# One layer's attention loop on three engines: GpSimd's inverse roots ahead of the keys' low parts, ScalarE's exponential ahead of the turned MLP rows' copies, the up weights' low parts two tiles later

## The diff under test

Five things are moved; no operation is added, removed or resized, and there is no transfer among them.

1. GpSimd: `root3` comes after `weights` and before `g_low`, and is made for tile n+5 in turn n instead of n+4 (that of tile 4 ahead of the loop). `mlp_root` too comes ahead of `g_low`.
2. VectorE: `normed_low` of tile n+3 comes before `mlp_normed` and `normed`, not after them.
3. ScalarE: `mlp_columns` comes after the exponential, `g_high` and the up weights' high part, not before them.
4. The up weights' low parts ("a") go from turns 9 to 12 to turns 11 to 14.
5. The loop of GpSimd marks the last three batches instead of two, so that no root is asked for beyond tile 15.

```diff
-            out += [("T", s - 1), ("a", s - 1)] if 1 <= s <= QC else []
+            out += [("T", s - 1)] if 1 <= s <= QC else []
+            out += [("a", s - 3)] if 3 <= s <= QC + 2 else []
...
                         if k + 3 < left:
                             normed(i, k + 3)
-                        for move, t in feed(a, i, k):
-                            if move == "T":
-                                mlp_columns(0, t, bank=6)
                         if k + 2 < left:
                             weights(i, k + 2)
...
                         for move, n in feed(a, i, k):
-                            if move == "X":
+                            if move == "T":
+                                mlp_columns(0, n, bank=6)
+                            elif move == "X":
...
                             shifted(i, k + 2)
+                        if k + 3 < left and i + (k + 3) // 2 >= PARTS3:
+                            normed_low(i, k + 3)
                         for move, t in feed(a, i, k):
                             if move == "T":
                                 mlp_normed(0, t)
                         if k + 4 < left:
                             normed(i, k + 4)
-                        if k + 3 < left and i + (k + 3) // 2 >= PARTS3:
-                            normed_low(i, k + 3)
                         if k + 2 < left:
                             inverse(i, k + 2)
...
                         bias(i, k)
-                        if k + 4 < left:
-                            root3(i, k + 4)
                         if k + 2 < left:
                             weights(i, k + 2)
+                        for move, t in feed(a, i, k):
+                            if move == "N":
+                                mlp_root(0, t)
+                        if k + 5 < left:
+                            root3(i, k + 5)
                         if i + k + PARTS3 < B:
                             g_low(i + k + PARTS3, 1 - k)
...
-                            if move == "N":
-                                mlp_root(0, t)
-                            elif move == "a":
+                            if move == "a":
                                 mlp_up_low(t)
...
                     root3(0, k + 2)
                     weights(0, k)
+                root3(0, 4)
                 g_low(PARTS3, 0)
-                for i in range(B - 2):
+                for i in range(B - 3):
                     batch(i)
+                batch(B - 3, left=6)
                 batch(B - 2, left=4)
                 batch(B - 1, left=2)
```

## The program it belongs to

```python
def _layer_norm(x, scale, offset):
    mu = jnp.mean(x, axis=-1, keepdims=True)
    var = jnp.var(x, axis=-1, keepdims=True)
    return (x - mu) * jax.lax.rsqrt(var + LN_EPS) * scale + offset

def _cross_attention(q_in, kv_in, wq, bq, wk, bk, wv, bv, wo, bo, bias_k, bias_v):
    ...
    logits = jnp.einsum('bqhk,bthk->bhqt', qh, kh) / scale
    weights = jax.nn.softmax(logits, axis=-1)
    ctx = jnp.einsum('bhqt,bthk->bqhk', weights, vh).reshape(b, q_len, H * K)
    return ctx @ wo + bo

x = x + _cross_attention(_layer_norm(x, ...), xf_1, ...)
x = x + _cross_attention(_layer_norm(x, ...), xf_2, ...)
h = _layer_norm(x, ln_mlp_scale, ln_mlp_offset)
h = jax.nn.gelu(h @ w_fc1 + b_fc1, approximate=False) @ w_fc2 + b_fc2
return x + h
```

## Where the time went without the edit

| what | value |
|---|---|
| median of 3 runs | 1107.76 us (1105.26 to 1110.13) |
| profiled execution | 1105.58 us |
| its span, first to last instruction | 1103.8 us |
| mean granted TensorE clock | 0.989 |
| PE busy | 1013.5 us, 92% |
| DVE busy | 732.4 us, 66% |
| ACT busy | 624.9 us, 57% |
| POOL busy | 503.4 us, 46% |
| one exponential of a tile on ACT (L1263), mean of 32 | 1.07 us |

### Its profile

One profiled execution on the slowest core, in us unless ns is written; L12 is line 12 of the kernel. 1 busy time (PEld: TensorE's weight loads), 2 busy tenths in 40 slices (PEclk: granted clock), 3 DMA queues, 4 the chain that ended last, 5 costly groups with the idle time before them and its releaser, 6 DMA issues.

```text
span 1103.8 us, 18788 instructions
## 1 busy us (share of the span) xinstructions
PE 1013.5 (92%) x6628; PEld 765.2 (69%) x6628; DVE 732.4 (66%) x1518; ACT 624.9 (57%) x1138; POOL 503.4 (46%) x456
## 2 busy tenths in 40 slices
PE   6887879799999889999999989999999999889998
PEld 3666665466655556777688857887888678767887
DVE  5878775566677461455588876774889677764553
ACT  3777874466666663566378734443787444346543
POOL 3878775533330041112144446764444267646341
PEclk9999999999999999999999999999999999989999
DMA  9010013633332200200022300000331200000000
GB/s 301 12 31 2 1 35 100 178 95 94 95 99 62 78 28 11 68 1 20 20 79 95 106 1 1 1 1 1 96 97 58 77 1 1 1 1 1 20 29 29
DMA packets 37154, 55.97 MB, mean 51 GB/s; under 512 B 12550, under 2 KB 29510, under 8 KB 34758
## 3 DMA queue, kind: packets, MB, share of 16 engines
q1 hardware_dynamic: 34998, 54.25, 16.1%
q10 hardware_dynamic: 2064, 0.52, 0.2%
HBM read 45.34 MB, written 9.18 MB: 49 GB/s over the span
## 4 chain that ended last, share of the span: by engine, by line
PE 70%; DVE 8%; issue 6%; POOL 5%; ACT 5%; SPq 2%; DMA 2%; ACTq 0%; DVEq 0%; POOLq 0%
PE ps L918 8%; PE ps L1216 8%; PE ps L1092 8%; PE ps L988 5%; PE ps L1191 5%; PE ps L1103 4%; PE ps L1113 4%; PE ps L869 4%; PE ps L836 3%; PE ps L767 3%; PE ps L989 3%; PE ps L850 2%; ACT pT L1260 2%; ACT p L1263 1%; SPq L589 1%
## 5 line engine op out<-in xcount | busy, mean ns | idle before, releaser
L1814 DVE TENSOR_REDUCE nm<-ps 128x1 f32<-128x320 f32 x256 | 114.3, 486 | 54.7 <-PE ps L836 52.5
L1260 ACT ACTIVATE pT<-ps 128x512 f32<-128x512 f32 (+1 forms) x144 | 73.9, 563 | 119.2 <-PE ps L1207 90.7
L1216 PE MATMUL ps<-v,pT 128*128 128x256 f32 x512 | 120.4, 389 | 8.7 <-DVE xr L2095 5.6
L2336 POOL TENSOR_TENSOR wl<-bun_m,wh 128x512 fp32r<-128x512 f32 x64 | 80.5, 1262 | 100.3 <-ACT wh L1260 100.3
L1216 PEld LDWEIGHTS ps<-v,pT 128*128 128x128 f32 x512 | 95.8, 192 | 27.8 <-ACT pT L1260 10.5
L2395 POOL TENSOR_TENSOR pn<-p,sm 128x1024 f32<-128x1024 f32 x32 | 60.9, 1903 | 99.0 <-DVE sm L2084 99.0
L988 PE MATMUL ps<-wb,hid_high 128*128 128x512 f32 x256 | 96.8, 415 | 0.0
L1263 ACT ACTIVATE pT<-ps 128x512 f32<-128x512 f32 x160 | 85.3, 607 | 15.9 <-PE ps L850 15.7
L1263 ACT ACTIVATE p<-p 128x1024 f32<-128x1024 f32 (+1 forms) x64 | 68.5, 1071 | 44.9 <-DVE p L2076 42.4
L1191 PE MATMUL ps<-gs,hs 128*128 128x512 f32 x288 | 77.3, 420 | 3.1 <-DVE hs L2089 3.1
L836 PE MATMUL ps<-ks,qs 97*128 97x320 bf16 x256 | 69.4, 305 | 10.6 <-DVE nm L1814 6.3
(11 more groups left out here) (242 smaller groups left out, 2686.9 us busy)
## 6 DMA issues: line engine op xcount, KB each, us to landing
bun_m<-in_heads SPq DMA_DIRECT2D x32, 515.0 KB, 3.5
ks<-k_parts SPq DMA_DIRECT2D x48, 160.0 KB
qs<-q_parts SPq DMA_DIRECT2D x48, 128.0 KB
q_parts<-qp SPq DMA_DIRECT2D x8, 384.0 KB, 3.3
k_parts<-kp SPq DMA_DIRECT2D x8, 384.0 KB, 3.4
w<-in_w SPq DMA_DIRECT2D x2, 1024.0 KB, 4.8
xr<-in_x SPq DMA_DIRECT2D x1, 2048.0 KB, 15.9
out<-xr SPq DMA_DIRECT2D x16, 128.0 KB, 1.7
```

The source lines that it names most:

```text
L1216: last = mm(o, pT3[half][:, n, :], v3[:, bass.ds(i, 1), 4 * half + n, :], start=half == 0 and n == 0, stop=half == 1 and n == 3)
L1260: return nc.scalar.activation(o, x, ACT.Identity, bias=bias, scale=scale)
L1814: v.tensor_reduce(nm1[i % 2][:, t, h:h + 1], ps[:, u % 2, 0:KEYS1], X, ALU.max, negate=True).then_inc(D1t["maxima"].sem, 1)
L2336: g.tensor_tensor(wl3[m % 2][:, cols], bun[m % BUNS][:, cols], wh3[m % 2][:, cols].bitcast(F32), ALU.subtract).then_inc(GH["low"].sem, 1)
```

## A guess before measuring

PE was taken to set the time, so its waits were time to be had: 4.5 + 2.55 + 0.4 + 10.4 - 0.45 - 1.3 = 16.1 us off 1107.76 gave 1091.7 us, range 1086 to 1100.5.

## Timing with the edit

The kernel now needs 1.4% less time.

The changed kernel takes 1092.05 us (median of 4 runs, 1088.59 to 1096.82) against 1107.72 us (4 runs, 1105.26 to 1110.13): a ratio of 0.9862, 95% interval 0.9829 to 0.9895. The profiled execution took 1091.74 us, with a span of 1089.9 (before 1103.8) and a mean granted clock of 0.992 (0.989). The forecast was 1091.7, in a range of 1086 to 1100.5.

What follows compares the result with a forecast made beforehand.

Steps and rivals of the forecast that it cites:

- first attention, tile 15's scores: First attention: an earlier tile 4, then eleven tiles at PE's 7.65 us, bring tile 15's scores 4.5 us sooner.
- start of the second: Second attention's start: tile 4's scores come 2.55 us sooner, bounds 0.4 to 3.3.
- steady turns of the second: Second attention, tiles 4 to 11: from 7.71 to PE's 7.65 us each, a gain of 0.4 us.
- MLP's turns: Second attention, tiles 11 to 15: four tiles take 31.4 instead of 41.88 us, a gain of 10.4.
- later end: Second attention's end: a low part ahead of the bias costs 1.26, sooner weights return 0.8; net 0.45 us late.
- half clock at the end: Matmuls behind PE's last wait in the second attention run at half clock, costing 1.3 us of 0 to 1.7.
- The first rival: The shared port makes GpSimd's loop the pace: 8.0 us steady turns, 8.3 with the MLP, 1099.8 us; chance 0.15.
- PE's wait for `hs` came from VectorE's order: MLP's turns: `hs` stood behind `hnm` and `hn`, each behind a GpSimd root; moving it ahead gains 10.4 us.
- a cover of 2 us: MLP's turns: copies `xc`, now behind the exponential, are ready 2 us before PE wants them; lateness beyond costs PE.
- PE's own 7.65 plus the transposes: MLP's turns: PE's own work of 7.65 us plus 0.2 for two transposes makes 7.85 a turn.
- The second: Rival: waits only change places, PE's MLP transposes waiting for `hnm`; no change, 1106 to 1108 us; chance 0.07.
- The third: Rival: GpSimd's root waits for VectorE's variance, delaying the keys' low part; slower, 1114.7 us; chance 0.05.

Runs made afterwards that it cites:

- u_exp: The changed kernel with part 3 undone (ScalarE's copies back ahead of the exponential): 1099.30 us, ratio 0.9921 to before.
- only_12: The kernel before with parts 1, 2 and 5 alone: 1094.32 us, ratio 0.9900 to before.
- u_a_again: The changed kernel with part 4 undone (up weights' low parts back at turns 9 to 12), run once more: 1090.23 us, ratio 0.9849 to before.
- u_root: The changed kernel with parts 1 and 5 undone (GpSimd's roots back behind low part and bias): 1094.65 us, ratio 0.9879 to before.

## Looking back

### Why the prediction was right, and where not

By its own terms, in us, from the two profiles (each a difference of starts, as in the table above; the sum is that of the unrounded terms):

| term | predicted | measured |
|---|---|---|
| first attention, tile 15's scores | 4.5 | 115.40 - 110.79 = 4.6 |
| start of the second | 2.55 | 29.25 - 26.73 = 2.5 |
| steady turns of the second | 0.4 | 53.94 - 53.44 = 0.5 |
| MLP's turns | 10.4 | 41.88 - 31.65 = 10.2 |
| later end | -0.45 | 16.02 - 16.52 = -0.5 |
| half clock at the end | -1.3 | last output to up projection, 3.34 - 5.03 = -1.7 |
| sum | 16.1 | 15.7 |

The span fell by 13.9, since the part ahead of the first attention, which the change does not touch, took 1.5 us more (637.49 against 635.97 at the first scores); what is left is 0.3 spread over the stages behind. The median fell by 15.7. Each term lies within 0.4 us of its forecast, so the total is not made of errors that cancel. That the median came within 0.3 us of its forecast is still luck in part: one set of runs moves by more than that.

**The start** went row by row as worked out. With the 1.52 us added by which this execution runs later: `hn` done at 657.87, measured 656.17 + 1.68 = 657.85; tile 2's weights 659.39, measured 659.36; second low part 661.78, measured 661.74; `hs` done 663.4, measured 663.31; scores 664.22, measured 664.24. `hn` was held to 0.14 us behind the low part's end. On the port, the trace agrees here with the rule of the Trainium skill that the prediction cites ("SBUF — State Buffer", "Who interferes with whom"): the low part had begun 0.83 us earlier, and `hn` took 1.68 instead of 0.41.

**The steady turns: right pace, wrong statement.** The prediction had `hn` ready in the middle of a low part in every turn and held by it. In the steady turn above, the low part ends at 931.01 and `hn` begins at 931.45, 0.40 long: VectorE first waits for PE's scores and does shift and `hs`, so `hn` comes when the low part is over and meets only the bias's tail. In each attention only two rows of `hn` grew, those of the start, where the forecast's sign was "many". The first rival did not show. `hnm` was held in three turns, by the bias (946.76 to 947.69, 0.15 behind the bias's end), at no cost. There its row begins 0.04 us ahead of the bias's, so which of the two had the port first can't be read from the starts of the rows.

**The MLP's turns: right size, failed step.** The step that fails is "PE's wait for `hs` came from VectorE's order", in front of which stood GpSimd's roots, as the whole cause of the 41.88 us. It gives part 3 no gain, only a cover of 2 us that might be used up; but part 3 alone takes 6.6 of the 10.2 us away, and parts 1, 2 and 5 without it only 6.2. The size came from PE's own 7.65 plus the transposes, a floor that any cause would reach once removed (measured 7.91 a turn), so the number coming true says nothing for the mechanism. The cause was a longer loop, seen in turns 9 and 10 of before. Its waits, 945 to 990 us, had it in their first line, and its timeline shows it link by link:

```profile
ACT xc L1260 <- PE ps L903: 20.6, 4, 7.5
```

```profile
951.21 1.23 DVE L2076 TENSOR_TENSOR p<-ps,p 128x1024 f32<-128x1024 f32 x1
...
954.81 0.41 PE L903 MATMUL ps<-cst,hnm 128*128 128x128 f32 x2 [0.22 <-issue]
955.26 0.81 ACT L1260 ACTIVATE xc<-ps,vec 128x128 f32<-128x128 f32 x2 [3.67 <-PE ps L903]
955.96 1.07 ACT L1263 ACTIVATE p<-p 128x1040 f32<-128x1040 f32 x1
957.06 1.24 DVE L2083 TENSOR_REDUCE sm<-p 128x16 f32<-128x1040 f32 x1 [2.35 <-ACT p L1263]
958.66 1.90 POOL L2395 TENSOR_TENSOR pn<-p,sm 128x1024 f32<-128x1024 f32 x1 [4.73 <-DVE sm L2084]
960.52 2.35 POOL L2405 TENSOR_TENSOR gs<-g,gs 128x1024 fp32r<-128x1024 f32 x1
...
965.30 0.54 POOL L2172 TENSOR_TENSOR mv<-mv,cst 128x1 f32<-128x1 f32 x1
965.88 0.41 DVE L2065 TENSOR_SCALAR hn<-xr,mv 128x255 f32<-128x255 f32 x1 [1.12 <-POOL mv L2172]
966.21 0.41 DVE L2089 TENSOR_TENSOR hs<-ps,hs 128x256 fp32r<-128x256 f32 x1
966.73 0.66 PE L903 MATMUL ps<-cst,hnm 128*128 128x128 f32 x2 [3.70 <-DVE hs L2089]
```

From transposes to transposes it is 966.73 - 954.81 = 11.92 us, through all four engines; in the rows left out GpSimd makes an MLP root, a low part of the up weights and a bias. The prediction read its last three links. The exponential could have run sooner: its input, the shift, was done at 951.21 + 1.23 = 952.44 and ScalarE was idle, but in ScalarE's list it stood behind the copies `xc`, which wait for the transposes. Part 3 cuts the loop at the exponential, parts 1 and 2 at the roots, part 4 takes a low part out of it, and each of them also shortens the stretches at half clock that PE's waits had behind them. That is why the gains alone (6.6, 6.2 and 3.35) add up to more than 10.2, and why undoing 1 or 2 alone shows nothing in these turns: with part 3 in place the loop stays cut.

**The end.** The bias moved as worked out: weights 8.50 behind tile 15's scores (8.4 predicted), the last output 8.02 behind them (8.05). The half clock was mis-sized: 1.7, the upper bound, not 1.3. PE's idle time of 2.9 us, on which that choice rests, has no working in the prediction (1.88 and the 0.45 make 2.3); it was 2.82, as tile 14's output, which waited 0.78 us for `xr` before, now waits 0.31. That this loss could be avoided was not asked; part 4, costed at 0.45 + 1.3, bought next to nothing in the new order. The forecast's own range adds up to 1088.9 to 1096.4 by its bounds, not 1088.5 to 1096; nothing hangs on it.

**Rivals.** The second had L904 waiting for `hnm`; it does so only where part 3 is missing (u_exp, only_12). The third did not show: in both loops of the changed kernel GpSimd waits for VectorE's `mv` only once, ahead of the turns (9.0 and 9.2 us, as before).

### What to carry to other kernels

When an engine waits for a name, follow the chain back until it returns to the waiting engine: the longest total in the waits was ScalarE's, an engine busy 42% of that stage, and an operation that stands ahead of a critical one in its list makes an idle engine the bottleneck. Here a floor of the pacing engine gave the gain well although the cause was misread; only the cause tells which parts of a change are needed, and in the new order part 4 was a cost. Edits that cut the same loop at different places must be tried both alone and undone, as neither of the two sets alone shows what each is worth.

### What was not expected of the hardware

- The half clock behind PE's last wait followed its length: 1.59, 1.88 us (u_a_again): 3.69 for the sixteen matmuls; 2.82 us: 5.38. But in u_root a wait of 1.36 us, with waits of 0.62 and 0.43 us in the 11 us ahead of it, had 5.38 behind it as well. The runs here don't tell what decides between the two.
- A `tensor_scalar` of VectorE held by a GpSimd operation ended 0.14 to 0.16 us behind its end, whichever that was (in the changed kernel a low part 2.37 long, a bias 0.74 long): so did all rows of `hn` and `hnm` that are longer than 0.5 us, in every profile, from 640 to 1010 us. Three rows of `hnm` in the changed kernel were held although they begin 0.04 to 0.12 us ahead of the bias's row.
- The part ahead of the first attention, the same instructions in each kernel, ended at 635.97 us in the profile of before and up to 642.01 in others, with half-clock stretches at other places and of 3.4 to 10.2 us.
